# A two-layer hypergraph-convolution kernel: 2 KB transfer runs and a re-ordered first batch

## Chip, cores and metric

The kernel runs on all 8 cores of one Trainium2 chip, each core with its own 16 of the 128 graphs and its own copy of the weights; the cores exchange nothing. The metric is device time in microseconds of the slowest core. A core has the matmul engine TensorE (PE), VectorE (DVE), ScalarE (ACT), GpSimd (POOL), and SyncE (SP), which here only issues transfers. Each works through its own instruction list in order and waits on semaphores.

## What is computed

For each graph, with H = (adj != 0), 128 x 128, w = first row of adj, x 128 x 512:

```python
def hypergraph_conv(x, adj, W, b):
    H = (adj != 0).astype(x.dtype)
    w = adj.reshape(N, -1)[:, :C]
    xw = jnp.einsum('ncd,hd->nch', x, W)
    Dn = jnp.einsum('nce,ne->nc', H, w);  Dn = jnp.where(Dn > 0, 1.0 / Dn, 0.0)
    Be = H.sum(axis=1);                   Be = jnp.where(Be > 0, 1.0 / Be, 0.0)
    m = Be[:, :, None] * jnp.einsum('nce,nch->neh', H, xw)
    return Dn[:, :, None] * jnp.einsum('nce,neh->nch', H, m) + b

h = jax.nn.relu(hypergraph_conv(x, adj, W1, b1))      # W1: 1024 x 512
h = layer_norm(h, gamma, beta)                        # over 1024
y = hypergraph_conv(h, adj, W2, b2)                   # W2: 512 x 1024
out = _layernorm(x + (y + x))                         # over 512
```

All inputs are float32, x is (128, 128, 512), adj (128, 128, 128).

## The kernel before

The convolution is a product with one small operator per graph, G = D^-1 H B^-1 H^T. A core treats its 16 graphs in 4 batches of 4 (GB = 4), so that a tile has 4 x 128 = 512 columns. Per batch:

1. **Operator.** DVE makes H^T (ht_sb, L609), its degrees and their reciprocals (L614 to L620); beht_w = H^T scaled by them, two graphs on DVE (L623), two on ACT (L492), with a 129th column that holds w. PE multiplies both (L290): S in 128 columns, D in the 129th. DVE takes D through six small steps (L632 to L635) and scales S into g_sb (L643, four operations); PE transposes (L298), ACT copies to gt (L501).
2. **aggregate_x** (L310): four stripes `dt` of 128 features, each for 4 graphs, into two alternating banks p_at. Float32 products are made from high and low parts in a faster type: ACT writes the high part (ath, L513), DVE the low part (atl, L655). The same split is made of W1 (w1h L518 on ACT; w1l on DVE L650 for pieces 1 and 3, on POOL L952 for pieces 0 and 2), of W2 (w2h L522, w2l L660) and of gt (gth L509 on ACT, gtl L960 on POOL).
3. **hidden** (L318, L319, L323): 8 hidden tiles `ht` x 4 stripes x 3 terms (high x high, high x low, low x high), each a matmul of 512 columns, into three alternating banks p_main. ACT takes relu twice and squares (L527, L532, L536); DVE makes rl (L846) and the two running sums for the layer norm. The rings rr and rq have 4 places.
4. **project** (L445 to L447): for each graph 8 x 3 terms with W2, whose rows ACT and DVE have multiplied by gamma. The layer norm is applied after it: DVE's `centre` (L761) subtracts mean times cbb, `normalised` (L771) multiplies and adds wbb. cbb and wbb are made once, in batch 0: DVE sums gamma and beta times the W2 rows in 8 chained steps each (L666/L670, L676/L680), high and low parts are split (L579, L581 on ACT, L686 on DVE), and PE sums over partitions (column_sums L365/L367, weight_beta L373/L375); ACT copies (L583, L585).
5. **aggregate_y** (L402 to L405), then DVE adds the residual 2x + b2 (L802, residual made in L696) and takes statistics, POOL a power, ACT the last normalisation (L540), SP stores.

The work of batch b + 1's operator and x stripes is laid between the terms of batch b; the last graph's aggregate_y is done inside batch b + 1, after hidden tile 1. All of this order is written out by hand: `between_terms` and `body` on PE, `body` on ACT and DVE. In batch 0, PE computes tiles 0 and 1 together, stripe by stripe, in `first_hidden`; `keep_warm` issues matmuls on a tile of ones while PE has no data.

At the start SP issues in this order: adj of batch 0 in two halves (512 B runs), x of batch 0 (2 KB runs), four pieces of W1 (two hidden tiles each, 1 KB runs), three vectors in rows of 32 B, half of W2, adj of batch 1; and, when W1's pieces 0 and 1 are split, the other half of W2 and b2. ACT's order at the start is scale_edges(0), split_w1(0), copy_gt(0), split_w1(1), stripes 0 and 1, split_w1(2), stripe 2, split_w1(3), split_w2(0), stripe 3, split_w2(1) and (2), relu(0, 0).

Of the kernel before, what the change touches and what calls it, by code (L numbers as in the profile page):

```python
# [6 lines left out]
F32 = mybir.dt.float32  # L7
F32R = mybir.dt.float32r
ALU = mybir.AluOpType
# [16 lines left out]
def adj_resnorm_kernel(nc, x, adjt, w1t, b1, gamma, beta, w2t, b2, out):  # L26
# [6 lines left out]
    N, C, DI = x.shape  # L33
    DH = w1t.shape[1]
    assert C == P and N % GB == 0 and DI == COLS and w2t.shape == (DH, DI)
    NB = N // GB
    DT = DI // P
    HT = DH // P
    MAIN = 3
# [7 lines left out]
    W1_LOADS = HT // W1_TILES  # L47
    assert (HT + GB) % MAIN == 0 and HT == 8 and DT == 4 and GB == 4 and NB >= 3

    x_v = x.rearrange("(n g) c d -> n c g d", g=GB)  # L50
    adjt_v = adjt.rearrange("(n g) e c -> n e g c", g=GB)
    out_v = out.rearrange("(n g) c d -> n c g d", g=GB)
    w1_v = w1t.rearrange("(t p) h -> p t h", p=P)
    w2_v = w2t.rearrange("(t p) d -> p t d", p=P)

    with ExitStack() as ctx:
# [6 lines left out]
        def sem(name):  # L63
# [11 lines left out]
        b1c = sb("b1c", [P, HT])  # L75
        gammac = sb("gammac", [P, HT])
        betac = sb("betac", [P, HT])
# [7 lines left out]
        x_ring = [sb(f"x_sb{i}", [P, GB, DI]) for i in range(2)]  # L85
# [44 lines left out]
        s_and_d = [acc[:, :HALF * (P + 1)].rearrange("p (g c) -> p g c", g=HALF) for acc in (p_prep, p_stat)]  # L130
        halves = [slice(i * HALF, (i + 1) * HALF) for i in range(2)]
# [13 lines left out]
        w2_halves = x_ring[1], t_sb  # L145
# [9 lines left out]
        adj_loaded = [sem(f"adj_loaded{i}") for i in range(2)]  # L155
# [5 lines left out]
        w1l_ready = [sem(f"w1l_ready{i}") for i in range(W1_LOADS)]  # L161
        w2h_ready, w2l_ready = sem("w2h_ready"), sem("w2l_ready")
# [5 lines left out]
        s_done, gt_done, at_done = (sem(n) for n in ("s_done", "gt_done", "at_done"))  # L168
# [7 lines left out]
        ht_ready, w_ready, be_steps, beht_first_ready, d_steps, g_ready = (  # L176
            sem(n) for n in ("ht_ready", "w_ready", "be_steps", "beht_first_ready", "d_steps", "g_ready"))
# [14 lines left out]
        BE_STEPS, D_STEPS, VAR1_STEPS, SUM_STEPS = 6, 6, 6, HT - 1  # L192
# [16 lines left out]

        def batches(body):  # L210

            for b in range(NB):
                body(b, b == 0, b == NB - 1)


        @block.sync
        def _(sp):
            def load_adj(b):

                if b > 0:  # L220
                    sp.wait_ge(ht_ready, 2 * b)
                    sp.wait_ge(w_ready, b)
                for half, graphs in enumerate(halves):
# [776 lines left out]
```

## Time and profile before

| | us |
|---|---|
| median of 3 runs | 242.24 (241.41 to 263.72) |
| profiled execution | 242.22 |
| its span, slowest core (core 5) | 240.7 |
| spans of the 8 cores | 239.3 to 240.7 |

The span is the time from the first to the last instruction of a core; the profiled execution's time has some 1.5 us around it. Mean granted clock of PE is 0.97 to 0.99 on the cores. In the rows of the timeline, the first number is the start in us from the span's start, the second the length in us, then come engine, line and operation; a matmul's length overlaps that of the next one, so the distance of two starts is its cost. Times on a line with "x2" cover both instructions.

### The profile page before, as it was taken

Reading aid. Unit: us, or ns where it says so; the run is one execution under the profiler, and the core shown is the slowest. Engines: PE = TensorE matmul, PEld = TensorE weight load, DVE = VectorE, ACT = ScalarE, POOL = GpSimd, SP = SyncE. Lnnn points to the kernel's source line nnn. Section 1 sums busy time; section 2 is a strip of 40 time slices with the busy share of each in tenths; the row PEclk is TensorE's granted clock in tenths of the full one; section 3 lists DMA queues with packets and bytes.
Section 4 is the critical chain, followed back from the end, with each engine's and each line's share of the span. In section 5 each row is a group of like instructions: output and inputs, shape, how many; then the busy total and the mean of one; then the engine's idle time right before and its main releaser. Section 6 shows DMA issues by size and latency. Waiting matters only on the chain.

```text
span 240.7 us, 3843 instructions; the slowest of 8 cores (239.3 to 240.7 us)
## 1 busy us (share of the span) xinstructions
PE 223.5 (93%) x1065; PEld 184.4 (77%) x1065; DVE 182.7 (76%) x387; ACT 109.2 (45%) x180; POOL 36.5 (15%) x48
## 2 busy tenths in 40 slices
PE   7659999879989999999999999999999999999981
PEld 7558888658867788888888888888888888888770
DVE  3515999999899869994875579994885479757782
ACT  2156897912141597740222678630222777601221
POOL 1035021000201215000101322001021250001023
PEclk9968999999999999999999999999999999999998
DMA  5997501040000000830230004000000004000013
GB/s 74 275 267 223 170 1 44 10 168 0 0 0 3 0 1 11 247 138 0 62 116 0 0 3 170 6 1 4 0 0 0 3 1 174 0 3 0 0 53 123
DMA packets 10212, 14.15 MB, mean 59 GB/s; under 512 B 848, under 2 KB 4944, under 8 KB 10192
## 3 DMA queue, kind: packets, MB, share of 16 engines
q1 hardware_dynamic: 10192, 13.91, 18.8%
q8 instruction: 9, 0.15, 0.3%
q14 instruction: 11, 0.09, 0.1%
HBM read 9.71 MB, written 4.19 MB: 58 GB/s over the span
## 4 chain that ended last, share of the span: by engine, by line
PE 63%; DVE 16%; issue 9%; DMA 4%; ACT 4%; DVEq 1%; SPq 1%; POOLq 0%; POOL 0%; ACTq 0%
PE p_main L319 10%; PE p_main L318 10%; PE p_main L323 10%; PE p_main L445 6%; PE p_main L447 6%; PE p_main L446 6%; PE p_at L310 5%; DMA t_sb<-w1t 4%; DVE centred L670 2%; DVE ys L771 2%; PE p_stat L446 2%; PE p_stat L445 2%; PE p_stat L447 2%; DVE w2l L660 1%; PE p_agg L402 1%
## 5 line engine op out<-in xcount | busy, mean ns | idle before, releaser
L318 PE MATMUL p_main<-ath,w1h 128*128 128x512 f32 x128 | 51.6, 403 | 0.0
L319 PE MATMUL p_main<-ath,w1l 128*128 128x512 f32 x128 | 51.0, 398 | 0.0
L323 PE MATMUL p_main<-atl,w1h 128*128 128x512 f32 x128 | 50.1, 397 | 0.0
L445 PE MATMUL p_main<-w2h,rh 128*128 128x512 f32 x96 | 39.1, 408 | 0.9 <-DVE w2l L660 0.5
L447 PE MATMUL p_main<-w2h,rl 128*128 128x512 f32 x96 | 37.9, 395 | 0.0
L446 PE MATMUL p_main<-w2l,rh 128*128 128x512 f32 x96 | 37.8, 394 | 0.0
L846 DVE TENSOR_TENSOR rl<-rr,rh 128x512 fp32r<-128x512 f32 x32 | 22.3, 697 | 11.4 <-ACT rr L532 11.3
L323 PEld LDWEIGHTS p_main<-atl,w1h 128*128 128x128 f32 x128 | 24.4, 190 | 5.8
L318 PEld LDWEIGHTS p_main<-ath,w1h 128*128 128x128 f32 x128 | 24.4, 190 | 5.5
L319 PEld LDWEIGHTS p_main<-ath,w1l 128*128 128x128 f32 x128 | 24.4, 191 | 5.5
L592 ACT ACTIVATE yh<-ys 128x512 fp32r<-128x512 f32 x15 | 9.5, 632 | 40.7 <-DVE ys L771 40.7
L527 ACT ACTIVATE rh<-p_main,b1c 128x512 fp32r<-128x512 f32 x32 | 21.8, 680 | 11.0 <-PE p_main L323 10.9
L943 POOL TENSOR_TENSOR small<-small,neghalf 128x1 f32<-128x1 f32 x16 | 12.1, 755 | 84.6 <-DVE small L817 84.6
L513 ACT ACTIVATE ath<-p_at 128x512 fp32r<-128x512 f32 x16 | 9.5, 594 | 31.9 <-PE p_at L310 31.7
L310 PEld LDWEIGHTS p_at<-gt,x_sb 128*128 128x128 f32 x128 | 18.1, 209 | 6.4 <-issue 5.2
L310 PE MATMUL p_at<-gt,x_sb 128*128 128x128 f32 x128 | 18.6, 294 | 4.6 <-ACT gt L501 3.5
L445 PEld LDWEIGHTS p_main<-w2h,rh 128*128 128x128 f32 x96 | 18.1, 188 | 5.4 <-issue 1.7
L532 ACT ACTIVATE rr<-p_main,b1c 128x512 f32<-128x512 f32 x32 | 21.7, 679 | 0.0
L536 ACT ACTIVATE rq<-rr 128x512 f32<-128x512 f32 x32 | 20.2, 633 | 3.2 <-ACT rr L532 0.4
L447 PEld LDWEIGHTS p_main<-w2h,rl 128*128 128x128 f32 x96 | 18.0, 188 | 4.3
L446 PEld LDWEIGHTS p_main<-w2l,rh 128*128 128x128 f32 x96 | 18.1, 189 | 3.6
L540 ACT ACTIVATE t_sb<-t_sb,small 128x512 f32<-128x512 f32 x15 | 12.2, 810 | 15.8 <-POOL small L946 15.8
(124 smaller groups left out, 350.5 us busy)
## 6 DMA issues: line engine op xcount, KB each, us to landing
x_sb<-x SPq DMA_DIRECT2D x4, 1024.0 KB, 7.4
out<-t_sb SPq DMA_DIRECT2D x3, 1024.0 KB, 4.4
adjt_sb<-adjt SPq DMA_DIRECT2D x8, 128.0 KB, 3.5
t_sb<-w1t SPq DMA_DIRECT2D x2, 512.0 KB, 10.8
resid<-w1t SPq DMA_DIRECT2D x2, 512.0 KB, 12.6
x_sb<-w2t SPq DMA_DIRECT2D x1, 1024.0 KB, 9.6
t_sb<-w2t SPq DMA_DIRECT2D x1, 1024.0 KB, 6.9
out<-t_sb SPq DMA_DIRECT2D x4, 256.0 KB, 2.0
```

What stands on the lines that cost most here:

```text
L310: last = pe.matmul(p_at[dt % 2][:, g * P:(g + 1) * P], x_ring[b % 2][:, g, dt * P:(dt + 1) * P], gt[:, g], start=True, stop=True)
L318: pe.matmul(p_main[ht % MAIN][:], w1h[:, dt, cols], ath[:, dt], start=dt == 0, stop=False)
L319: pe.matmul(p_main[ht % MAIN][:], w1l[:, dt, cols], ath[:, dt], start=False, stop=False)
L323: last = pe.matmul(p_main[ht % MAIN][:], w1h[:, dt, cols], atl[:, dt], start=False, stop=dt == DT - 1)
L445: pe.matmul(acc, rh[:, ht, rows], w2h[:, ht, piece.cols], start=ht == 0, stop=False)
L446: pe.matmul(acc, rh[:, ht, rows], w2l[:, ht, piece.cols], start=False, stop=False)
L447: last = pe.matmul(acc, rl[:, ht, rows], w2h[:, ht, piece.cols], start=False, stop=ht == HT - 1)
L527: act.activation(rh[:, ht], p_main[ht % MAIN][:], ACT.Relu, bias=bias).then_inc(rh_ready, 1)
L532: act.activation(rr[:, ht % RS], p_main[ht % MAIN][:], ACT.Relu, bias=bias).then_inc(r_ready, 1)
L536: act.activation(rq[:, ht % RS], rr[:, ht % RS], ACT.Square).then_inc(q_ready, 1)
L540: act.activation(t_sb[:, g], t_sb[:, g], ACT.Identity, bias=bias2[:, g:g + 1], scale=rstd2[:, g:g + 1]).then_inc(norm_ready, 1)
L846: dve.tensor_tensor(rl[:, ht], rr[:, ht % RS], rh[:, ht].bitcast(F32), ALU.subtract)\
```

## The change

The host now hands every input over in the order in which it is loaded, so that each run is 2 KB: adj as (batch, partition, graph, column), x as (batch, stripe, partition, graph, column), W1 as (piece, half of the stripes, partition, stripe, 256 columns), W2 by tile. b1, gamma and beta are one array and one transfer of 96 B per partition. The output is written in the kernel's own order and permuted on the host.

At the start, x and W1's piece 0 come in halves by stripe (`load_first`), each with its own semaphores, and are split in halves, W1's piece 0 by ACT and DVE, no longer by POOL. D has matmuls of its own ahead of S in batch 0 (`first_degrees`, one column each). In every batch H^T is made by one DVE operation instead of two, and the chain of scales is one instead of two halves; ACT scales two of the four graphs of S, and after batch 0 all four of beht_w. W2's first splits on ACT stand behind all stripes. In batch 0's projection the next operator, its transposes, the statistics, the stripes of the next x and the aggregations have later places; the aggregations of graphs 2 and 3 are done inside batch 1.

The core of the diff (the index changes that follow from the new layouts are left out):

```diff
@@ SP
+            def load_first(half):
+                dts = halves[half]
+                sp.dma_start(x_ring[0][:, dts], x[0, dts].rearrange("t p g c -> p t g c"))\
+                  .then_inc(x_first_loaded[half], 16)
+                sp.dma_start(w1_stage[0][:, dts], w1t[0, half]).then_inc(w1_first_loaded[half], 16)
...
             load_adj(0)
-            load_x(0)
-            for i in range(W1_LOADS):
-                cols = slice(i * W1_TILES * P, (i + 1) * W1_TILES * P)
-                sp.dma_start(w1_stage[i], w1_v[:, :, cols]).then_inc(w1_loaded[i], 16)
-            for col, vec in ((b1c, b1), (gammac, gamma), (betac, beta)):
-                sp.dma_start(col[:], vec).then_inc(consts_loaded, 16)
+            for half in range(2):
+                load_first(half)
+            load_w1(1)
+            sp.dma_start(vectors_sb[:].rearrange("p v t -> p (v t)"), vectors).then_inc(consts_loaded, 16)
+            load_w1(2)
+            load_w1(3)
+            load_w2(0)
             load_adj(1)
@@ PE
+            def first_degrees():
+                pe.wait_ge(ht_ready, 1)
+                pe.wait_ge(w_ready, 1)
+                for g in range(GB):
+                    last = pe.matmul(first_d[:, g:g + 1], ht_sb[:, g], beht_w[:, g, P:], start=True, stop=True)
+                last.then_inc(first_d_done, 1)
...
-                if i == 0 and ht == (3 if first else 1) and not last_batch:
+                if (i, ht) == (1, 2) and first:
+                    operator(b + 1)
+                if (i, ht) == ((2, 0) if first else (0, 1)) and not last_batch:
                     transpose_operator(b + 1)
+                if (i, ht) == (2, 5) and first:
+                    aggregate_x(b + 1, 0)
+                if (i, ht) == (3, 3) and first:
+                    aggregate_x(b + 1, 2)
-                if (i, ht) == (1, 6 if first else 2):
+                if (i, ht) == ((2, 3) if first else (1, 2)):
                     statistics(b, last_batch)
-                if (i, ht) == (2, 1) and first:
+                if (i, ht) == (2, 4) and first:
                     column_sums()
-                if (i, ht) == (2, 5) and first:
+                if (i, ht) == (2, 7) and first:
                     weight_beta()
-                if (i, ht) == ((3, 2) if first else (2, 4 if last_batch else 3)):
+                if (i, ht) == ((3, 6) if first else (2, 4 if last_batch else 3)):
                     aggregate_y(b, of_batch[0])
-                if (i, ht) == (3, 6) and first:
-                    aggregate_y(b, of_batch[1])
...
-            keep_warm(11)
+            keep_warm(8)
+            first_degrees()
+            keep_warm(5)
             operator(0)
-            keep_warm(7)
+            keep_warm(3)
             pe.wait_ge(ident_ready, 1)
             transpose_operator(0)
+            keep_warm(2)
             first_hidden()
...
-                    if ht == 1:
+                    if ht == 0 and b == 1:
+                        aggregate_y(b - 1, pieces(b - 1)[-2])
+                    if ht == (2 if b == 1 else 1):
                         aggregate_y(b - 1, pieces(b - 1)[-1])
-                    if ht == (6 if first else 5) and not last_batch:
+                    if ht == 5 and not first and not last_batch:
                         operator(b + 1)
...
-                    if not last_batch:
+                    if first and i > 1:
+                        aggregate_x(b + 1, 2 * i - 3)
+                    elif not first and not last_batch:
                         aggregate_x(b + 1, i)
-                    if i == 2 and not first:
+                    if i == (3 if first else 2):
                         aggregate_y(b, of_batch[1])
@@ ACT, start
             scale_edges(0)
-            split_w1(0)
+            scale_last_graphs(0)
             copy_gt(0)
-            split_w1(1)
+            split_first_w1(0)
             split_at(0, 0)
             split_at(0, 1)
+            split_first_w1(1)
+            split_at(0, 2)
+            split_w1(1)
+            split_at(0, 3)
             split_w1(2)
-            split_at(0, 2)
             split_w1(3)
-            act.wait_ge(consts_loaded, 48)
+            act.wait_ge(consts_loaded, 16)
             split_w2(0)
-            split_at(0, 3)
             split_w2(1)
             split_w2(2)
@@ DVE, operator
+                last_graphs = halves[1]
+                dve.tensor_tensor(drec[:, last_graphs], drec[:, last_graphs], above[:, last_graphs], ALU.mult)
...
+                for g in range(HALF):
+                    last = dve.tensor_scalar(g_sb[:, g], s_and_d[0][:, g, :P], above[:, g:g + 1],
+                                             drec[:, g:g + 1], ALU.mult, ALU.mult)
@@ DVE, start
             scale_operator(0)
+            split_first_w1(0)
             split_at(0, 0)
             split_at(0, 1)
+            split_first_w1(1)
+            split_at(0, 2)
             split_w1(1)
-            split_at(0, 2)
-            dve.wait_ge(consts_loaded, 48)
-            add_gamma(0)
+            split_at(0, 3)
             split_w1(3)
-            split_at(0, 3)
-            for ht in range(1, HT // 2):
+            dve.wait_ge(consts_loaded, 16)
+            for ht in range(HT // 2):
                 add_gamma(ht)
-            beta_after = (0, 1, 3, 4)
+            beta_after = (2, 4, 5, 6)
@@ DVE, after the hidden tiles of batch 0
+                if first:
+                    edge_scales(b + 1)
                 sum_blocks(b, 0)
                 add_square(b, HT - 1)
                 sum_blocks(b, 1)
                 if first:
+                    scale_operator(b + 1)
                     for ht in range(HT // 2, HT):
                         add_gamma(ht)
-                    add_beta(4)
-                    add_beta(5)
+                    for ht in range(HT // 2, HT):
+                        add_beta(ht)
+                    split_sum(0)
                 first_norm(b)
                 if first:
-                    split_sum(0)
-                    add_beta(6)
-                    add_beta(7)
-                    residual(b, 0)
                     split_sum(1)
-                    residual(b, 1)
                 centre(b, of_batch[0])
-                residual(b, 2 if first else 3)
+                residual(b, 0 if first else 3)
...
-                    if first and i == 1:
-                        residual(b, GB - 1)
+                    if first and i < 3:
+                        residual(b, i + 1)
@@ POOL
-            for i in (0, 2):
...
+            pool.wait_ge(w1h_ready[2], 1)
+            pool.tensor_tensor(w1l[:, :, cols], w1_stage[2], w1h[:, :, cols].bitcast(F32), ALU.subtract)
```

## Rows read from the trace of the kernel before

**Rows 1.** The page: busy time of each engine, share of span, instructions

```profile
PE 223.5 (93%) x1065; PEld 184.4 (77%) x1065; DVE 182.7 (76%) x387; ACT 109.2 (45%) x180; POOL 36.5 (15%) x48
```

**Rows 2.** Stages: us, busy PE, PEld, DVE, ACT, POOL; PE clock, DMA share, GB/s

```profile
12.00:18.00 6.00, 3.52 (x17) 3.55 (x17) 0.67 (x1) 3.15 (x5) 2.36 (x1) 0.62 0.93 268
...
32.00:52.00 20.00, 18.01 (x82) 13.95 (x80) 19.89 (x46) 14.09 (x26) 2.57 (x1) 1.00 0.22 67
...
96.00:140.00 44.00, 44.00 (x215) 36.53 (x214) 32.69 (x68) 18.08 (x31) 4.45 (x7) 1.00 0.24 78
```

**Rows 3.** Chain of waits, start of the kernel: start us, us, what

```profile
2.55 10.38 DMA t_sb<-w1t
```

**Rows 4.** Timeline of the start: start us, us, engine, line, operation

```profile
6.81 0.48 DVE L623 TENSOR_SCALAR beht_w<-ht_sb,small 128x128 f32<-128x128 f32 x2
...
8.23 0.16 DVE L632 TENSOR_SCALAR small<-p_prep 128x2 f32<-128x2 f32 x1 [0.94 <-PE p_prep L290]
...
9.05 0.73 DVE L643 TENSOR_SCALAR g_sb<-p_prep,small 128x128 f32<-128x128 f32 x2
...
10.56 0.41 PE L298 MATMUL p_stat<-ident,g_sb 128*128 128x128 f32 x2 [0.21 <-DVE g_sb L643]
...
13.01 1.06 ACT L518 ACTIVATE w1h<-t_sb 128x1024 fp32r<-128x1024 f32 x1 [5.30 <-DMA t_sb<-w1t]
...
13.97 0.37 ACT L501 ACTIVATE gt<-p_prep 128x256 f32<-128x256 f32 x1
...
14.48 3.76 PE L310 MATMUL p_at<-gt,x_sb 128*128 128x128 f32 x16 [3.51 <-ACT gt L501]
...
17.89 0.77 PE L318 MATMUL p_main<-ath,w1h 128*128 128x512 f32 x1
```

**Rows 5.** Transfer view, packets of 2 to 9, 10 to 13, 15 to 19 us

```profile
DMA packets 923, 1.04 MB, mean 148 GB/s; under 512 B 32, under 2 KB 544, under 8 KB 923
...
DMA packets 1061, 1.09 MB, mean 363 GB/s; under 512 B 32, under 2 KB 1028, under 8 KB 1061
...
DMA packets 990, 0.85 MB, mean 213 GB/s; under 512 B 424, under 2 KB 735, under 8 KB 990
```

**Rows 6.** Timeline of PE, first stripe and fourth stripe of tile 0, batch 1

```profile
79.31 0.39 PE L318 MATMUL p_main<-ath,w1h 128*128 128x512 f32 x1
...
81.86 0.39 PE L323 MATMUL p_main<-atl,w1h 128*128 128x512 f32 x1
```

**Rows 7.** Timeline of DVE in the first batch

```profile
23.71 1.22 DVE L650 TENSOR_TENSOR w1l<-resid,w1h 128x1024 fp32r<-128x1024 f32 x1
...
27.82 0.69 DVE L846 TENSOR_TENSOR rl<-rr,rh 128x512 fp32r<-128x512 f32 x1
...
55.63 3.28 DVE L670 SCALAR_TENSOR_TENSOR centred<-t_sb,gammac,centred 128x512 f32<-128x512 f32 x4
...
66.11 0.74 DVE L761 SCALAR_TENSOR_TENSOR centred<-cbb,small,p_main 128x512 f32<-128x512 f32 x1
...
67.37 0.75 DVE L771 SCALAR_TENSOR_TENSOR ys<-centred,small,wbb 128x512 f32<-128x512 f32 x1
...
80.61 0.66 DVE L655 TENSOR_TENSOR atl<-p_at,ath 128x512 fp32r<-128x512 f32 x1
```

**Rows 8.** Timeline of POOL and DVE where both have work

```profile
14.21 2.36 POOL L952 TENSOR_TENSOR w1l<-t_sb,w1h 128x1024 fp32r<-128x1024 f32 x1 [12.46 <-ACT w1h L518]
...
19.64 1.22 DVE L650 TENSOR_TENSOR w1l<-t_sb,w1h 128x1024 fp32r<-128x1024 f32 x1
...
20.02 3.08 POOL L952 TENSOR_TENSOR w1l<-resid,w1h 128x1024 fp32r<-128x1024 f32 x1 [3.45 <-ACT w1h L518]
...
34.40 2.57 POOL L960 TENSOR_TENSOR gtl<-gt,gth 128x512 fp32r<-128x512 f32 x1 [11.30 <-ACT gth L509]
...
35.73 1.27 DVE L611 COPY beht_w<-adjt_sb 128x4 f32<-128x4 f32 x1
```

**Rows 9.** Stages of core 1, columns as in rows 2

```profile
48.50:52.00 3.50, 3.50 (x10) 2.09 (x9) 3.50 (x7) 0.13 (x1) 0.00 (x0) 0.57 0.25 72
```

More of the change, by code:

```diff
@@ L23, with adj_resnorm_kernel @@
 Piece = namedtuple("Piece", "n g cols halved y_acc agg_acc")
[L26 to L37, printed above, removed]
+def adj_resnorm_kernel(nc, x, adjt, w1t, vectors, w2t, b2, out):
+    NB, DT = x.shape[:2]
+    DI = DT * P
+    W1_LOADS, W1_COLS = w1t.shape[0], w1t.shape[4]
+    DH = W1_LOADS * W1_COLS
     HT = DH // P
+    assert x.shape == (NB, DT, P, GB, P) and adjt.shape == (NB, P, GB, P) and out.shape == (NB, P, GB, DI)
+    assert w1t.shape[1:4] == (2, P, DT // 2) and w2t.shape == (HT, P, DI) and vectors.shape == (P, 3 * HT)
     MAIN = 3
@@ L289, in operator @@
                         g = half * HALF + i
-                        last = pe.matmul(s_and_d[half][:, i], ht_sb[:, g], beht_w[:, g], start=True, stop=True)
+                        cols = slice(0, P if b == 0 else P + 1)
+                        last = pe.matmul(s_and_d[half][:, i, cols], ht_sb[:, g], beht_w[:, g, cols], start=True, stop=True)
                     last.then_inc(s_done, 1)
             def transpose_operator(b):
-                for half in range(2):
-                    pe.wait_ge(g_ready, 2 * b + half + 1)
+                for half, ready in enumerate((g_first_ready, g_last_ready)):
+                    pe.wait_ge(ready, b + 1)
                     for g in range(HALF):
@@ L513, in split_at, with split_first_w1 @@
                 act.activation(ath[:, dt], p_at[dt % 2][:], ACT.Copy).then_inc(ath_ready, 1)
+            def split_first_w1(half):
+                act.wait_ge(w1_first_loaded[half], 16)
+                dts = halves[half]
+                act.activation(w1h[:, dts, :W1_COLS], w1_stage[0][:, dts], ACT.Copy).then_inc(w1h_first_ready, 1)
             def split_w1(i):
@@ L850, in body @@
                         add_square(b, ht - 1)
-                    if ht == 1 and not first:
-                        before = pieces(b - 1)[-1]
-                        add_residual(b - 1, before)
-                        piece_statistics(before)
-                        graph_statistics(before)
-                        graph_variance(b - 1, GB - 1)
+                    if ht == 0 and b == 1:
+                        finish_graph(b - 1, pieces(b - 1)[-2])
+                    if ht == (2 if b == 1 else 1) and not first:
+                        finish_graph(b - 1, pieces(b - 1)[-1])
                     if first:
@@ L867, in body @@
                         residual(b, residual_after.index(ht))
+                if first:
+                    edge_scales(b + 1)
                 sum_blocks(b, 0)
@@ L966, in _ @@
             batches(body)
-_INS = ["x", "adjt", "w1t", "b1", "gamma", "beta", "w2t", "b2"]
+_INS = ["x", "adjt", "w1t", "vectors", "w2t", "b2"]
 def build_program(shapes):
```

214 lines of the change are left out of this document (131 added, 83 removed).

## Prediction

> **What bounds the kernel now.** I read the page first: TensorE (PE) is busy for 93% of the span, VectorE (DVE) for 76% [rows 1]. A busy PE would make it the bound everywhere, so the stages came next [rows 2]. From 96 to 140 us PE is busy in all 44.00 us at full clock: the later batches run at PE's pace, and nothing in the diff makes their work smaller. The first batch is different. From 12 to 18 us PE is busy for 3.52 of 6 us at a mean clock of 0.62, and from 32 to 52 us DVE is busy for 19.89 of 20 us while PE is not (18.01). So a gain can come only from the start and from the first batch, and there DVE is nearly full.
>
> The chain of waits puts the start down to the first W1 piece: issued at 2.55 us, it took 10.38, so it landed at 12.93 [rows 3]. The timeline shows the rest [rows 4]: ScalarE (ACT) splits it at 13.01; only behind it in ACT's order come the copies of the transposed operator (13.97), so PE aggregates x from 14.48 and starts on W1 at 17.89. The 3.76 us for two stripes of x are at the half clock of 1.2 GHz: PE had ended the transposes at 10.97 and then stood still. At full clock a stripe is then about 0.94 us.
>
> **The start.** Up to the first W1 matmul 0.26 MB of adj, 1.05 MB of x and 0.52 MB of W1 were needed, 1.84 MB in all. From 2 to 9 us the queue moved 1.04 MB, and from 10 to 13 us it ran at 363 GB/s [rows 5]. 1.84 MB are reached at 9.0 + 0.80/0.363 = 11.2 us and landed at 12.93: a lag of 1.7 us behind the mean bytes. The changed kernel needs adj and half of x and of the W1 piece: 0.26 + 0.52 + 0.26 = 1.04 MB, reached at 9.0. Adj is one transfer instead of two, so all behind it is issued up to 0.5 us earlier, which I take. First halves landed: 9.0 + 1.7 - 0.5 = 10.2 us (bounds: 9.5, if the lag shrinks with the pieces; 11.5, if the low early rate lasts).
>
> For the longer runs I count nothing more. Between 10 and 13 us 1028 of 1061 packets were under 2 KB, which are W1's runs of 1 KB, and they went at 363 GB/s [rows 5]. The Trainium skill ("DMA: Bandwidth & Descriptors", Specifications) puts line rate at 512 B and up: by that the new layout as such would bring nothing even for adj, whose runs were 512 B, where I had taken at most the 0.5. The slow 213 GB/s of 15 to 19 us held 424 packets under 512 B, mostly the three vector transfers with 128 rows of 32 B each; they are one transfer now.
>
> D ahead of S: between S and the scaled operator lay the six small steps on D, 8.23 to 9.05 us, and the four scalings of 0.36 each [rows 4]. The steps now lie under S, and ACT takes half of the scalings: 0.8 + 0.6 us less, with 0.2 back for a new product of two small tiles and the queue's turns. The transposes end at about 9.8 instead of 10.97, the first copy a little later, just ahead of the data at 10.2. So this is hidden, and its cover is worth 0.9 us: without it the copies would end at about 11.
>
> ACT now does the copies, then half the weight piece (half of 1.06 us, some 0.6), then the stripe (0.6). Stripe 0: 10.0 to 10.9; weights split by 10.9; stripe split by 11.5; first W1 matmul at about 11.7 us. PE starts 6.2 us earlier and, without the long idle, at full clock.
>
> **Where that goes.** After 11.7 PE does 12 matmuls of (81.86 - 79.31)/11 = 0.232 us [rows 6] and two stripes of 0.9 until the fourth stripe is there: 11.7 + 2.8 + 1.8 = 16.3. ACT then splits that stripe (to 17.1), W1 piece 2 (1.06, to 18.1) and piece 3 (to 19.2). DVE's part of piece 3, which opens an unbroken run of DVE work, was at 23.71 and can be at 19.2. The run from there to the first rl at 27.82 [rows 7] keeps its length of 4.1 us: plus 4.5.
>
> But GpSimd (POOL) keeps piece 2. It starts at 18.1 and takes 2.36 us when alone [rows 8], to 20.5. Two pairs of rows say that DVE and POOL exclude one another. POOL's split from 20.02 took 3.08 instead of 2.36 us, and DVE's L650 beside it ended at 20.86. And DVE's copy of 4 columns at 35.73 took 1.27 us, to 37.00, where POOL's gtl ended at 36.97. So DVE waits from 19.2 to 20.5: minus 1.3. The Trainium skill ("SBUF — State Buffer", SBUF: two separate sides) has a lock held for a whole instruction, also between a DVE operation with two SBUF inputs and a POOL operation that reads SBUF; by it the sum is the same 1.3. Could such operations overlap, it would be 1.3 better (rival A). gtl's own collision costs its 1.1 us before and after.
>
> DVE's work from the first rl to the first centre is 66.11 - 27.82 = 38.3 us [rows 7]. The next operator's scales are moved behind the hidden tiles, not removed; their halves go to ACT: two scalings of 0.48 together (0.4 net) and two of 0.73 together (0.64 net, 0.14 back for the product) [rows 4]: 0.9 less. Two residuals move from before the first centre to after it: no change in the sum.
>
> PE's new waits: the operator sits inside the second projection and waits for its edge scales, about 1 us; PE is ahead of DVE there, so the cover is DVE's own queue. The column sums need sum_low, which now stands behind eight gamma and beta steps of 0.8 us (four took 3.28 [rows 7]). From there PE needs 0.24 + 0.7 + 0.9 + 1.4 + 0.5 (a matmul, three terms, a stripe, six terms, weight_beta) and ACT 0.75 for wbb, 4.5 us. Until it wants wbb DVE has first_norm 1.5, the other low part 0.6, centre and residual 1.3: 3.4. So DVE waits 1.1, taken as 1.2: a new loss, that beta steps had filled before.
>
> From the first ys (67.37) to the last split of the next x (80.61, 0.66 long) DVE has the same steps but for the residuals moved there. PE used that split in the matmul at 81.86 [rows 6], 0.6 us after it was there; it will now be waiting for it: plus 0.6. One aggregation more is then still to do, three matmuls of 0.232: minus 0.7. The next x is loaded behind the same steps as before and wanted later: no cost. After that PE is the bound as before.
>
> **Sum**: 4.5 - 1.3 + 0.9 - 1.2 + 0.6 - 0.7 = 2.8. The profiled execution took 242.22 us in time for 240.7 of span, and the median of the runs is 242.24, so one base serves both: 242.2 - 2.8 = 239.4 us.
>
> **Rivals.**
> A. DVE and POOL overlap in the split of piece 3: 1.3 more, 238.1. For it: no row has DVE held up with two SBUF tensors as inputs, the one held up was a copy. Against: [rows 8].
> B. DVE is not the bound and PE keeps its start: 6.2, and PE's 1.99 us idle of 32 to 52, less 0.7: 7.5, 234.7 us. Against: 19.89 of 20 us busy, and little taken off DVE.
> C. The chain is later: the halves land at 11.5 instead of 10.2, or PE's waits drop its clock where PE matters, above all ahead of the last stripe's split of the second batch, where it may wait 3 to 4 us (estimate: four to five DVE steps more than PE has work). On core 1 a stretch after a wait ran 3.50 us at a mean clock of 0.57 [rows 9], hidden there under DVE. 3.5 x 0.43 = 1.5; each costs 1.3 to 1.5: 240.7 to 240.9.
> D. Slower: W2's first half. ACT's splits of it and DVE's gamma steps stand ahead of relu 0 and of rl 0. It lands when 0.26 + 1.05 + 2.10 + 0.01 + 1.05 = 4.47 MB are through: at 363 GB/s 8.5 + 3.43/0.363 + 1.7 = 19.7 us, early enough. At the 213 GB/s of 15 to 19 us it is 8.5 + 16.1 + 1.7 = 26.3; rl 0 is then at 26.3 + 2.9 = 29.2, 1.4 later than before, and with the terms behind it (0.9 - 1.2 + 0.6 - 0.7 = -0.4) the time is 244.0. It comes out slower once the half lands after about 24.5 us. Against: the small packets of that slow stretch are a third now.
>
> **How the numbers follow.** Forecast 0.42 (its own range 238.5 to 240.4), A 0.20, B 0.08, C 0.20, D 0.10. I predict 239.4. The range is 235.5 to 242.0: it leaves out B and D. 2% is 4.8 us, about what a measurement of this kernel can tell from no change: faster is under 237.4, which takes B, half of A, and an eighth of the forecast, rounded up for errors that add: 0.25. Slower by over 2% (247) needs D with a clock loss on top: 0.04. Within 2%: 0.71.
>
> **What would show it.** Stripe 0 near 10.0 us at full clock; first W1 matmul near 11.7; DVE's piece 3 starting when POOL's piece 2 ends, near 20.5; first rl near 24.6; first centre near 60.4; DVE waiting for wbb; PE waiting for the next batch's last stripe split, which ends near 78; later batches unchanged. It is wrong if PE is busy through the first projection, if W2's half lands after 22 us, or if the clock falls between 70 and 80 us.

## The result, and the profile after

The changed kernel takes 245.62 us in the median of 4 runs (245.50 to 245.69), where 239.4 was predicted. Against the kernel before on the same chip the ratio is 1.0158, with a 95% interval from 1.0132 to 1.0184: slower by 1.6%. The ratio compares the executions in the chip's fast state alone (241.41 and 242.24 us before); two more of before took 263.7 and 264.5 us in its slow state and are left out. The profiled executions took 245.66 us now and 242.22 before.

The spans of the cores are to be read first. Before they lay within 1.4 us of each other. Now they are a ladder:

```profile
core 3: 244.1 us, clock 0.977
...
core 4: 241.8 us, clock 0.970
core 5: 239.9 us, clock 0.988
```

The time is that of the slowest core, so two cores are shown from here on: core 5, whose start went as predicted, and core 3, the slowest. The page's totals, which are of core 3 and answer to [rows 1], say little: PE has 3.7 us more, and eight rows of matmuls more, which are D's.

```profile
PE 227.2 (93%) x1073; PEld 187.4 (77%) x1073; DVE 181.8 (74%) x363; ACT 113.2 (46%) x195; POOL 34.4 (14%) x47
```

The stages of core 5 that answer to [rows 2] (us, busy PE, PEld, DVE, ACT, POOL, PE clock, DMA share, GB/s). The later batches are as before, PE busy in 44.00 of 44 us; the first batch's middle is new, with 3.78 us of idle PE where 1.99 stood, and at a mean clock of 0.91:

```profile
32.00:52.00 20.00, 16.22 (x67) 12.64 (x66) 18.82 (x39) 8.72 (x18) 0.32 (x1) 0.91 0.18 61
96.00:140.00 44.00, 44.00 (x214) 36.44 (x214) 32.67 (x67) 20.09 (x35) 4.46 (x7) 1.00 0.16 61
```

**The start.** The timeline of core 5 answers to [rows 4]: D's products, S, the transposes, stripe 0 of x, the first product with W1. A plain float32 product leaves two rows, so D's four products are x8 and the five warming products between D and S are x10:

```profile
5.01 1.21 PE L300 MATMUL p_at<-beht_w,ht_sb 128*128 128x1 f32 x8
6.08 1.36 PE L293 MATMUL p_agg<-ones 128*128 128x128 f32 x10
...
7.28 0.61 PE L315 MATMUL p_prep<-beht_w,ht_sb 128*128 128x128 f32 x4
...
8.88 0.41 PE L323 MATMUL p_prep<-ident,g_sb 128*128 128x128 f32 x2
...
9.95 1.99 PE L339 MATMUL p_at<-gt,x_sb 128*128 128x128 f32 x16
...
11.88 0.47 PE L347 MATMUL p_main<-ath,w1h 128*128 128x512 f32 x1
```

The same of core 3. The ten warming rows between D and S take 2.48 us instead of 1.36, the first four of S 1.06 instead of 0.61, about twice as long: PE is at half pace there. S starts 1.6 us later, the transposes 2.6, the first W1 product 2.6:

```profile
5.02 1.71 PE L300 MATMUL p_at<-beht_w,ht_sb 128*128 128x1 f32 x8
...
6.59 2.48 PE L293 MATMUL p_agg<-ones 128*128 128x128 f32 x10
...
8.86 1.06 PE L315 MATMUL p_prep<-beht_w,ht_sb 128*128 128x128 f32 x4
...
11.48 0.38 PE L323 MATMUL p_prep<-ident,g_sb 128*128 128x128 f32 x2
...
14.46 0.47 PE L347 MATMUL p_main<-ath,w1h 128*128 128x512 f32 x1
```

POOL and DVE then exclude one another as [rows 8] had it. On core 3 DVE's piece 3 takes 2.59 us beside POOL's piece 2 and ends behind it, and the first rl follows at 27.40. (On core 5 DVE's piece starts at 19.36, POOL's at 18.46, and the first rl at 24.83.)

```profile
21.03 2.41 POOL L1034 TENSOR_TENSOR w1l<-resid,w1h 128x1024 fp32r<-128x1024 f32 x1 [19.27 <-ACT w1h L577]
...
21.93 2.59 DVE L723 TENSOR_TENSOR w1l<-resid,w1h 128x1024 fp32r<-128x1024 f32 x1 [1.20 <-ACT w1h L577]
...
27.40 0.69 DVE L930 TENSOR_TENSOR rl<-rr,rh 128x512 fp32r<-128x512 f32 x1
```

**The waits.** What PE waited for on core 3 from 30 to 105 us (us in total, times, longest); core 5 has the same five within 0.1 us:

```profile
PE p_main L479 <- DVE rl L930: 3.8, 2, 2.4
PE p_main L347 <- ACT ath L567: 2.1, 1, 2.1
PE p_main L352 <- DVE atl L728: 1.1, 1, 1.1
PE p_agg L397 <- DVE yl L759: 0.9, 1, 0.9
PE p_prep L315 <- ACT beht_w L536: 0.5, 1, 0.5
```

Two pieces of the timeline of core 3. First, the column sums: DVE makes the low part late, so PE's L397 is late, and with it all that stands behind it in PE's order up to L405 and ACT's copy to wbb; DVE's ys waits 1.62 us for that. From the first centre to the first ys it is 2.97 us, where [rows 7] has 1.26.

```profile
62.30 0.47 PE L397 MATMUL p_agg<-yl,ones_r 128*128 128x512 f32 x1 [0.90 <-DVE yl L759]
...
64.18 0.74 DVE L838 SCALAR_TENSOR_TENSOR centred<-cbb,small,p_main 128x512 f32<-128x512 f32 x1
...
66.30 0.60 ACT L650 ACTIVATE wbb<-p_prep 128x512 f32<-128x512 f32 x1 [1.25 <-PE p_prep L405]
67.15 0.75 DVE L848 SCALAR_TENSOR_TENSOR ys<-centred,small,wbb 128x512 f32<-128x512 f32 x1 [1.62 <-ACT wbb L650]
```

Second, the beginning of batch 1, which answers to [rows 6]. ACT's rounding of the last x stripe stands behind a normalisation that waits for POOL, and PE behind both. From 82.57 to 86.2 us the matmuls of 512 columns start 0.26 to 0.43 us apart instead of 0.23:

```profile
78.84 0.81 ACT L599 ACTIVATE t_sb<-t_sb,small 128x512 f32<-128x512 f32 x1 [1.73 <-POOL small L1029]
...
79.56 0.58 ACT L567 ACTIVATE ath<-p_at 128x512 fp32r<-128x512 f32 x1
...
80.28 0.47 PE L347 MATMUL p_main<-ath,w1h 128*128 128x512 f32 x1 [2.06 <-ACT ath L567]
...
81.22 0.66 DVE L728 TENSOR_TENSOR atl<-p_at,ath 128x512 fp32r<-128x512 f32 x1
...
82.03 0.47 PE L352 MATMUL p_main<-atl,w1h 128*128 128x512 f32 x1 [1.06 <-DVE atl L728]
...
82.83 0.63 PE L435 MATMUL p_agg<-yl,gth 128*128 128x512 f32 x1
83.26 0.63 PE L347 MATMUL p_main<-ath,w1h 128*128 128x512 f32 x1
```

The stages say why: the mean granted clock is 0.63 and 0.81 of full there, so for a part of both it stood at the lower of its two levels, 1.2 GHz; (0.37 + 0.19) x 3 = 1.7 us is an estimate of what that costs. It fell so on cores 0, 1, 3, 4 and 7. Cores 2, 5 and 6 had the same two waits and kept the full clock. On core 4 it fell already within the first wait, and the granted clock is 0.68, 0.50 and 0.68 in the three stages from 76 to 85 us (stages of core 3, columns as above):

```profile
79.00:82.00 3.00, 0.69 (x2) 0.30 (x3) 2.84 (x7) 1.76 (x3) 0.00 (x0) 1.00 0.00 0
82.00:85.00 3.00, 2.97 (x9) 2.34 (x10) 0.69 (x1) 1.33 (x3) 1.31 (x2) 0.63 0.00 0
85.00:88.00 3.00, 3.00 (x12) 2.43 (x11) 2.06 (x4) 1.62 (x4) 0.00 (x0) 0.81 0.00 0
```

Put side by side, with the same five marks in each timeline (us; "batch 2" is its first W1 product):

| | before, core 5 | after, core 5 | after, core 3 |
|---|---|---|---|
| first rl | 27.82 | 24.83 | 27.40 |
| first rl to first centre | 38.29 | 36.77 | 36.78 |
| first centre to first ys | 1.26 | 2.96 | 2.97 |
| first ys to last low part of x of batch 1 | 13.24 | 14.07 | 14.07 |
| from there to batch 2 | 51.31 | 52.44 | 53.98 |
| batch 2 | 131.92 | 131.07 | 135.20 |

From batch 2 to the end both kernels need 108.7 to 109.0 us on every core. (SP waits 2.1 to 2.2 us for its last store, where it waited 1.7 to 1.8; PE's part of the stretch is shorter by nearly as much.) So all of the loss lies ahead of batch 2: up to the first rl the slowest core gained 0.4 us, where 3.2 were expected, and from there to batch 2 it needs 3.7 more.

### The profile page after: what moved, and what is told of

It reads as the page before. It is cut to its first block, busy times and chain, and to the rows that moved or that the text cites. A ratio compares the mean times of both kernels' runs of the same rounds, so it can differ in the third digit from the quotient of the medians.

```text
span 244.1 us, 3848 instructions; the slowest of 8 cores (239.9 to 244.1 us)
## 1 busy us (share of the span) xinstructions
PE 227.2 (93%) x1073; PEld 187.4 (77%) x1073; DVE 181.8 (74%) x363; ACT 113.2 (46%) x195; POOL 34.4 (14%) x47
## 4 chain that ended last, share of the span: by engine, by line
PE 66%; DVE 16%; issue 10%; ACT 4%; DVEq 1%; POOLq 0%; POOL 0%; ACTq 0%
PE p_main L352 8%; PE p_main L347 8%; PE p_main L348 8%; PE p_main L479 7%; PE p_main L481 7%; PE p_main L480 6%; PE p_at L339 5%; PE p_agg L293 3%; DVE wbb L753 2%; DVE ys L848 2%; DVE sums L781 2%; PE p_stat L480 2%; PE p_stat L479 2%; PE p_stat L481 2%; ACT yh L657 1%
## 5 line engine op out<-in xcount | busy, mean ns | idle before, releaser
L479 PE MATMUL p_main<-w2h,rh 128*128 128x512 f32 x96 | 39.8, 415 | 3.8 <-DVE rl L930 3.8
L481 PE MATMUL p_main<-w2h,rl 128*128 128x512 f32 x96 | 38.6, 402 | 0.0
L480 PE MATMUL p_main<-w2l,rh 128*128 128x512 f32 x96 | 38.3, 399 | 0.0
L347 PEld LDWEIGHTS p_main<-ath,w1h 128*128 128x128 f32 x128 | 24.5, 191 | 8.7 <-issue 3.0
L348 PEld LDWEIGHTS p_main<-ath,w1l 128*128 128x128 f32 x128 | 24.5, 192 | 5.6
L586 ACT ACTIVATE rh<-p_main,vectors_sb 128x512 fp32r<-128x512 f32 x32 | 21.7, 679 | 9.5 <-PE p_main L352 9.4
L1026 POOL TENSOR_TENSOR small<-small,neghalf 128x1 f32<-128x1 f32 x16 | 11.6, 722 | 87.8 <-DVE small L894 87.8
L591 ACT ACTIVATE rr<-p_main,vectors_sb 128x512 f32<-128x512 f32 x32 | 21.7, 679 | 0.0
L567 ACT ACTIVATE ath<-p_at 128x512 fp32r<-128x512 f32 x16 | 9.5, 594 | 25.9 <-PE p_at L339 25.9
L480 PEld LDWEIGHTS p_main<-w2l,rh 128*128 128x128 f32 x96 | 18.6, 193 | 3.8
L339 PEld LDWEIGHTS p_at<-gt,x_sb 128*128 128x128 f32 x128 | 16.5, 191 | 1.3
L1044 POOL TENSOR_TENSOR small<-small,neghalf 128x4 f32<-128x4 f32 x4 | 4.4, 1110 | 88.3 <-DVE small L827 88.3
## 6 DMA issues: line engine op xcount, KB each, us to landing
resid<-w1t SPq DMA_DIRECT2D x2, 512.0 KB, 10.8
```

The costliest lines, as they stand in the source:

```text
L339: last = pe.matmul(p_at[dt % 2][:, g * P:(g + 1) * P], x_ring[b % 2][:, dt, g], gt[:, g], start=True, stop=True)
L347: pe.matmul(p_main[ht % MAIN][:], w1h[:, dt, cols], ath[:, dt], start=dt == 0, stop=False)
L348: pe.matmul(p_main[ht % MAIN][:], w1l[:, dt, cols], ath[:, dt], start=False, stop=False)
L479: pe.matmul(acc, rh[:, ht, rows], w2h[:, ht, piece.cols], start=ht == 0, stop=False)
L480: pe.matmul(acc, rh[:, ht, rows], w2l[:, ht, piece.cols], start=False, stop=False)
L481: last = pe.matmul(acc, rl[:, ht, rows], w2h[:, ht, piece.cols], start=False, stop=ht == HT - 1)
```

## The experiments

Theory: the start does what was predicted except on cores whose PE is still at half pace when S comes, and the later places cost 3 to 4.5 us through waits that they open and a fall of the clock. Rivals: the places cost little and the start is what fails; or DVE's chain alone decides, so that PE's waits and clock change nothing.

**The two halves of the change, each alone.** The new start with the old places (the new layouts, D ahead of S and the lighter chain of scales stay):

```diff
@@ PE, ACT and DVE of the changed kernel: places as before
-                if (i, ht) == (1, 2) and first:
-                    operator(b + 1)
...
+                if i == 0 and ht == (3 if first else 1) and not last_batch:
                     transpose_operator(b + 1)
...
-                if (i, ht) == (2, 4) and first:
+                if (i, ht) == (2, 1) and first:
                     column_sums()
```

> The changed kernel with the places of the next operator, the next x, the column sums and the aggregations put back to those of the kernel before; layouts, halves, D ahead of S and the start's order stay. Theory S (the later places cost the time; the start is a gain): the wait of 2.06 + 1.06 us ahead of the last x stripe of batch 1 is gone, time 239 to 241 us. Theory K (the start itself is the loss, since three cores run its matmuls at half pace and their first rl is only 0.4 us earlier than before): time 242 to 243 us, cores in two groups some 2.5 us apart. Were both small: as the changed kernel, 245.6.

Measured: 241.79 us (10 runs), ratio 0.9981 [0.9951, 1.0010], between the 239 to 241 of theory S and the 242 to 243 of theory K; the wait at the boundary is gone, as S had it, and one core lags the others by 1 to 2.5 us, as K had it. And the old start with the new places, the same edit the other way round:

> The kernel before with only the later places in batch 0. Theory S: 244 to 245.5 us, with PE waiting 2 to 3 us for the last x stripe of batch 1 and the clock at its lower level after that wait on most cores. Theory K: 242 to 243 us, the places alone cost nothing beyond 1 us.

Measured: 248.31 us (4 runs), ratio 1.0257 [1.0228, 1.0286], 2.8 us above the upper end of what theory S had. So the places alone cost 2.6%, and the start alone brings nothing that 10 runs resolve. The traces say more. With the start alone seven cores have their first rl at 24.5 to 24.9 us and spans of 236.9 to 238.3; one, core 7, has S at 8.86, its first rl at 27.15 and a span of 239.4, and it sets the time. In one of the ten executions no core lagged (spans of 237.0 to 237.7), and that one took 239.29 us. From first rl to batch 2 all eight need 103.3 to 103.5 us; the changed kernel needs 106.2 to 106.3 on cores 2, 5 and 6, which keep the clock there, and 107.7 to 108.0 on the others. The places therefore cost 2.9 us without and 4.3 to 4.6 with the fall of the clock. With the places alone it is worse, 108.1 to 110.7. The chain of scales is the heavier old one there (37.5 to 37.7 us from first rl to first centre, 36.3 to 36.8 in the changed kernel), and on five cores the clock falls behind the wait for the column sums too, so that first centre to first ys takes 4.3 to 4.6 us; on core 3 DVE's wait for wbb is 3.2 (its waits of PE, then its stages with PE alone):

```profile
PE p_agg L367 <- DVE yl L696: 2.5, 1, 2.5
...
PE p_main L318 <- ACT ath L521: 2.1, 1, 2.1
```

```profile
62.00:68.00 6.00, 4.48 (x17) 0.72 0.00 0
...
82.00:90.00 8.00, 5.84 (x18) 0.79 0.00 0
```

**The fall of the clock at the boundary.** PE's two waits in batch 1's first tile are filled with products of a tile of ones, which nothing reads:

```diff
+                    if (b, ht, dt) == (1, 0, DT - 1):
+                        pe.wait_ge(wbb_ready, 1)
+                        for _ in range(8):
+                            pe.matmul(p_prep[:, :P], ones[:], ones[:], start=True, stop=True)
...
+                    if (b, ht, dt) == (1, 0, DT - 1):
+                        for _ in range(4):
+                            pe.matmul(p_prep[:, :P], ones[:], ones[:], start=True, stop=True)
```

> The changed kernel with 8 and 4 matmuls on a tile of ones (0.247 us each at full clock) put where PE waits 2.06 and 1.06 us for the last x stripe of batch 1. They add no work beyond the wait. Theory C (the wait drops PE's clock on five of eight cores and the slow stretch costs them some 1.4 us): no granted clock below 1 between 76 and 88 us, the spans of those cores 1.2 to 1.5 us shorter, time 244.2 us. Theory W (the wait itself is the whole price, the clock counts for nothing): 245.6 us, or a little more.

Measured: 244.92 us (4 runs), ratio 1.0114 [1.0072, 1.0157]. The clock stays at 1.00 on every core (below: core 0, PE), and from the last low part of x to batch 2 it is 52.4 us on all eight cores, where four cores of the changed kernel had 54.0 and core 4 had 54.7. The fall is thus worth 1.55 us on those four and 2.25 on core 4. The time moved by less, 0.7 us between the medians and with intervals that overlap; 244.2 was expected. The profile shows where the rest went: its slowest core, core 1, has the first rl of core 3 above to the hundredth (27.40) and reaches batch 2 at 133.66 instead of 135.20, but it needs 110.1 us from there. SP waits 3.3 us there for the last store, 2.1 on core 3 of the changed kernel; cores 0 and 1 have it, the other six do not. Why a last store takes longer on some cores stays open; it takes up to 1.3 us more in several of the runs below, too.

```profile
79.00:82.00 3.00, 2.56 (x17) 1.00 0.00 0
82.00:85.00 3.00, 3.00 (x14) 1.00 0.00 0
```

The wait of SP for the last store, core 1 of this run (us in total, times, longest):

```profile
SPq L285 <- DMA out<-t_sb: 3.3, 1, 3.3
```

**The wait at the boundary.** The last x stripe is split earlier, ahead of the first normalisation on ACT and of the second residual addition on DVE:

```diff
@@ ACT and DVE
-                    if not last_batch and not (first and i == 0):
+                    if not last_batch and not (first and i in (0, 3)):
...
+                    if first and i == 2:
+                        split_at(b + 1, 3)
```

> The changed kernel with one more edit: the last x stripe of the second batch is split earlier, its rounding placed ahead of the first batch's first normalisation on ACT and its low part ahead of the second residual addition on DVE, so that both lie ahead of the boundary instead of behind it. Theory 'the boundary wait and the clock drop that follows it cost the slowest core': the waits of the aggregation for this stripe's high part (2.06 us) and low part (1.06 us) shrink to under 1 us together, no clock drop lies between 76 and 88 us, the stretch from the last low part of the stripe to the first product of batch 2 can no longer be compared as such, but batch 2 starts 2 to 3.5 us earlier on every core and the kernel takes 242 to 243.5 us. Rival 'DVE's chain is what decides and the aggregation only waits for it': the wait moves to the operator of batch 1 or to the residual, batch 2 starts within 0.7 us of where it did and the time is 245 to 246 us.

Measured: 243.46 us (241.84 to 244.44, 10 runs), ratio 1.0073 [1.0046, 1.0100]. The wait for ACT is gone, one of 1.2 us for DVE is left, and no clock falls at the boundary. From first rl to batch 2 it is 104.7 to 105.5 us on all cores, against 106.2 and 107.8. On cores with the same 36.8 us up to the first centre that is 0.8 from the wait, and 2.4 in all where the clock had fallen. The theory's time holds, at its upper edge; its 2 to 3.5 on every core was too much. These cores show one more thing. On cores 3, 5 and 6 the clock stayed full in the first projection, and from first rl to first centre they need 36.1 to 36.3; on the others it fell there and they need 36.6 to 36.8, with this wait of DVE (core 0, us in total, times, longest):

```profile
DVE small L699 <- PE p_prep L315: 0.6, 1, 0.6
```

PE is ahead of DVE in that stretch only until it computes the next operator at half clock. (On the three cores the clock had fallen at some 25.5 us instead, and this stretch shows no cost of it.)

**The start on cores at half pace.** Two edits: leave out the five warming products between D and S, or put D back into S's 129th column, with three warming products ahead of S and seven behind it.

```diff
             first_degrees()
-            keep_warm(5)
             operator(0)
```

> The changed kernel without the 5 matmuls on ones between D and S. On the three cores whose start is at half pace S then begins near 7.0 instead of 8.86 us. Theory K (these five matmuls hold S back on the slow cores): first rl on them 1.0 to 2.0 us earlier, slowest core 1 to 2 us shorter, time 244 us. Rival: with fewer matmuls PE comes to its full pace later, more cores run the transposes and the x stripes at half pace, time 246 us or more.

> The changed kernel with D back in S's 129th column in batch 0; 3 matmuls on ones ahead of S in place of 8 + 5, 7 behind it as in the kernel before. If D ahead of S is worth its 0.8 us of small steps: transposes 0.8 us later on the cores at full pace, time 246.4 us. If its four matmuls, which take 1.2 to 1.7 us of PE, cost more than they hide on the slow cores: S at 6.6 to 7.0 us on all cores, time 244.5 us.

Measured: 244.71 us, 1.0110 [1.0081, 1.0139], and 244.90 us, 1.0117 [1.0081, 1.0153] (4 runs each). Without the five, S starts at 6.4 to 6.8 us on all cores; those at half pace have their transposes at 9.7 to 9.9 instead of 10.8 to 11.5 and their first rl at 25.7 to 26.1 instead of 26.8 to 27.4. With D in S, transposes come at 9.1 to 9.9 and first rl at 25.0 to 25.9 on all cores. So five products meant to keep the clock up cost 1 us where it isn't up yet, and D ahead of S wins nothing for the latest core (26.1 us without the five, 25.9 with D in S); it helps only cores at full pace (24.2 to 25.2).

The traces bear on the cause of the half pace as well. The rows of S start 0.21 us apart at half pace and 0.11 at full. In the ten profiles with D ahead of S, 34 of 80 cores are at half pace when S starts. In the three with D in S (before, the places alone, and this one) it is 3 of 24, and two of these are at full pace before S ends; two more fell back within S. In the run with D in S all eight cores are at full pace by 7.1 us. So that cores start at half pace seems to be in part the work of the change itself. This is not shown: the run with D in S also has fewer warming products ahead of S, and no run changes D's products alone. S on a core at half pace without the five (core 1), and on one with D in S (core 0; it has 129 columns there):

```profile
7.67 1.06 PE L315 MATMUL p_stat<-beht_w,ht_sb 128*128 128x128 f32 x4
```

```profile
7.04 0.61 PE L307 MATMUL p_stat<-beht_w,ht_sb 128*128 128x129 f32 x4
```

The old places with the start without the five show it free of the rest:

> The new start with the places of the kernel before, and without the five warming matmuls between D and S. With those five it took 241.79 us, with its one slow-starting core at 239.4 us of span and the others at 236.9 to 238.3. Theory 'the slowest core is one whose TensorE is still at half pace at the start, and the warming matmuls between D and S make it later': the transposes of such cores come 1 us earlier, the spread of the cores shrinks and the time is 240.3 to 241.2 us. Rival 'the start is not what orders the cores': unchanged, 241.5 to 242.1 us.

Measured: 240.87 us (7 runs), ratio 0.9942 [0.9918, 0.9966], as the first theory had it: the latest first rl is 25.99 instead of 27.15, and the start of the change is a gain at last, of 0.6%.

**The lock, and DVE as the bound.** POOL's piece of W1 goes to DVE:

```diff
@@ DVE, start
+            split_w1(2)
...
@@ POOL
-            pool.wait_ge(w1h_ready[2], 1)
-            pool.tensor_tensor(w1l[:, :, cols], w1_stage[2], w1h[:, :, cols].bitcast(F32), ALU.subtract)
```

> The changed kernel with the low part of W1's piece 2 made by DVE instead of POOL. If DVE and POOL exclude one another (DVE's split of piece 3 took 2.59 instead of 1.22 us beside POOL): DVE is done with both 1.1 us earlier than with one, time 244.5 us. If they don't: 1.2 us more work on DVE's chain, 246.8 us.

Measured: 245.92 us, ratio 1.0149 [1.0100, 1.0198]. Both pieces now take 2.36 us on DVE together (the line below, core 0), and the first rl comes at 23.75 to 23.81 instead of 24.7 to 25.0 on cores 1, 6 and 7 at full pace: the lock's 1.1 us are real. (Core 2, at full pace too, has it at 24.81, as DVE waited 0.8 us for the first half of W2.) The time does not show it, and the expected 244.5 was missed; the slowest core of that profile had its first rl at 27.49.

```profile
20.78 2.36 DVE L723 TENSOR_TENSOR w1l<-resid,w1h 128x1024 fp32r<-128x1024 f32 x2 [0.26 <-ACT w1h L577]
```

Then the sums of W2 over gamma, eight DVE steps of 0.8 us, by 16 matmuls with ones instead:

```diff
@@ PE, behind the first graph's projection of each tile
+                        pe.matmul(p_agg[:], ones_r[:], w2h[:, ht], start=ht == 0, stop=False)
+                        last = pe.matmul(p_agg[:], ones_r[:], w2l[:, ht], start=False, stop=ht == HT - 1)
@@ DVE
-            for ht in range(HT // 2):
-                add_gamma(ht)
```

> The changed kernel with the sums over gamma times W2 made by PE, 16 matmuls of 512 columns on the split W2 inside the first projection, in place of eight chained steps and a split on DVE. If DVE's chain bounds the first batch (8 x 0.8 + 0.6 = 7.0 us less of it, of which the wait for wbb may take back 1 to 2): 239.5 to 241.5 us. If PE bounds it: 16 x 0.232 = 3.7 us more, less up to 3.8 us of waits for rl that it fills: 245.5 to 248 us.

Measured: 243.36 us (10 runs), ratio 1.0058 [1.0036, 1.0079], 2.3 us less than the change. That lies between the two expectations, 239.5 to 241.5 if DVE bounds the batch and 245.5 or more if PE does: DVE's busy time fell by 6.0 us, from 181.8 to 175.9, and a good third of it reached the end. Two cores at full pace have their first rl 1.1 us earlier (ACT's relu is next), one 2.2, those at half pace some 2.3, and the clock fell at the boundary on all eight cores, as PE waited there the same 2.1 us. The slowest core of the profile, core 2, was at full pace; its ACT waited 2.8 us for the first half of W2, and its first rl came at 25.64.

**Together.** The start without the five products, no POOL piece, gamma on PE, two scalings of the next operator back on DVE, once with the old places, once with the later places and the early split (there the scalings stay on ACT):

> The changed start with the places of before (as e1), without the five matmuls between D and S, POOL's W1 piece on DVE, two of beht_w's scalings back on DVE, and the gamma sums on PE. By the theory that DVE's chain and the slow start set the first batch: 1 us (short warm-up) + 1 us (POOL) + 2 us (gamma, as e3 against the changed kernel) under e1's 241.8: 238 us. If PE is the bound once the places are back: no better than 241 us.

> The changed kernel, later places and all, with everything that repaired one of its costs: the earlier split of the last x stripe, no warming matmuls between D and S, the low part of W1's third piece on DVE, and the sums of W2's columns by 16 TensorE matmuls. The same start with the places of the kernel before took 239.33 us. Theory 'the later places cost only through the waits that they open, which these edits close': 239 to 240 us, no more than 0.5 us from that kernel. Rival 'the places cost by themselves, by what they push into the stretch behind the first batch': 240.5 to 242.5 us, and the difference lies between the first low part of the result of batch 0's hidden layer and the first product of batch 2.

Measured: 239.33 us (4 runs), ratio 0.9885 [0.9858, 0.9911], with spans of 235.9 to 237.6; and 239.48 us (8 runs), ratio 0.9907 [0.9878, 0.9936]. Both beat both kernels; 238 was expected of the first, 239 to 240 of the second. The second took all later places, and its time can't be told from the first: nearly all that the places cost are their waits, and most of that can be won back. Nor do the places bring anything then. From first rl to batch 2 the first needs 103.8 to 104.2 us, the second 104.0 to 104.7 on six cores and 105.6 on cores 0 and 2. These two are at full pace from the start, and on them the transfers are the next limit: ACT waits 2.0 and 2.6 us for the first half of W2, PE 2.3 and 2.9 behind it, and the clock falls. Core 2, the slowest of that profile:

```profile
21.52 1.94 ACT L576 ACTIVATE w2h<-x_sb,vectors_sb 128x512 fp32r<-128x512 f32 x3 [2.64 <-DMA x_sb<-w2t]
24.75 0.47 PE L346 MATMUL p_main<-ath,w1h 128*128 128x512 f32 x1 [2.89 <-ACT rr L586]
```

No run has the new layouts alone, so what the 2 KB runs are worth stays open.

## Why the prediction was wrong, by its steps

**Right.** Stripe 0 near 10.0 at full clock (9.95 on core 5), first W1 product near 11.7 (11.88), DVE's piece 3 held until POOL's piece 2 ended (predicted 20.5; 20.86), first rl near 24.6 (24.83), W2's first half in time, DVE waiting for wbb, PE waiting for the last stripe's split, later batches unchanged; all of this on core 5. Rivals A and B fell. So did D as a price, though on core 4 W2's first half was there only at 21.27 us, between D's two estimates, and ACT waited 1.95 for it. The first centre came at 61.60 instead of 60.4 and the split ended at 79.3 instead of near 78, by the terms below. The Trainium skill ("SBUF — State Buffer", SBUF: two separate sides) has the lock held for a whole instruction; the trace agrees, 2.59 us for an operation that took 1.22 before [rows 8].

**Failed: 4.5 - 1.3 for the start, as a gain of the kernel.** It was worked out for one trace in which PE ran at full pace from 6.6 us on, and used for the slowest core. Of eight cores three started at half pace, with first rl at 26.8 to 27.4, a gain of 0.4 to 1.0 on 27.82. Before, this lateness was covered: core 7 of before has S at 7.63 and its transposes at 11.71, 1.7 later than core 5 (9.97), and both then waited for W1 until 13. The change took away that cover, W1's landing, and put D and five warming products ahead of S, whose price nearly doubles at half pace (1.36 to 2.48 us); and half pace at S came on more cores with it. "This is hidden" held for cores at full pace alone; it should have been asked what the same row is on the other seven.

**Mis-sized: - 1.2 for wbb.** The gap from first centre to first ys grew by 1.7 (2.97 less 1.26). The order of the mechanism was right.

**Mis-sized: 0.9 for DVE's lighter work.** Predicted was 38.3 less 0.9 less two residuals of 0.7, 36.0. It came to 36.1 to 36.3 on the cores that kept their clock (core 4 of the changed kernel, three cores of the early split), and to 36.7 or 36.8 on the rest, where PE's waits for rl of 1.44 and 2.34 us were followed by half clock, and the operator then held DVE up for 0.6. The start alone, with the residuals in their old place, has 37.5 to 37.7, 0.6 to 0.8 less than core 5 before. The two residuals, 1.4 us by the prediction, made the stretch behind the first ys only 0.8 longer. The step "PE is ahead of DVE there, so the cover is DVE's own queue" failed.

**Failed: + 0.6 - 0.7 for the boundary.** The stretch from the last low part to batch 2 was to grow by 0.1 us; it grew by 1.1 without and 2.7 with the fall of the clock. The split is used 0.8 us after its start where it was 1.25, so 0.45 of the 0.6 came; against it stand 0.7 for the expected aggregation, 0.5 for a wait that was not seen (L315 for ACT's scaled edge weights, at 99.9 us), 1.55 for the clock, and 0.4 that were not traced. The wait of 3.1 us itself was priced: rival C's "3 to 4 us", followed by its clock loss of 1.5. The wait came to 2.06 and 1.06 us and the loss to 1.55. What was wrong was to give it 0.20 and to price it against a core that otherwise gained 2.8. On core 3 the sum is 0.4 for the start, 1.5 to the first centre, - 1.7, - 0.8 (first ys to last split, residuals among it), - 1.1 and - 1.55: - 3.3, and batch 2 came 3.28 us later.

## What to carry to other kernels

A time on eight cores is that of the slowest: read a step's rows on every core before calling it covered, since a cover such as a late transfer also hides that the cores differ, and a change that removes it pays for the slowest of them. An operation moved later opens waits on engines that were ahead; add them up as gaps in PE's work, with what the clock costs behind them, and not only as lost time on the bound engine. Warming products ahead of work that is already due were paid at nearly twice the price on the cores that were at half pace, and those are the ones that set the time. And read the end of every core as well: a last store that took 1.2 us longer hid most of what an edit had won.

## What the runs showed of the hardware

Under the same instructions PE reaches full pace at different times on different cores of one run: ten warming rows from about 6.1 us took 1.36 us on core 5; from 6.59 they took 2.48 on core 3, whose S was also slow. The granted clock's column doesn't show it: it has 1.00 for core 3 from 6.5 to 9.5 us with 15 PE records, and 1.00 for core 5 with 27 in the same stretch. The trace's first record of the clock is at 11.1 us on core 3 and at 5.6 on core 5, and the column has 1.00 ahead of it. At the start the spacing of equal matmuls is the better witness. Core 3, then core 5:

```profile
6.50:9.50 3.00, 3.00 (x15) 1.00 0.59 184
...
6.50:9.50 3.00, 3.00 (x27) 1.00 1.03 309
```

And the same two waits, 2.06 and 1.04 to 1.06 us with two matmuls between them, were followed by half clock on four cores and by full clock on three; on core 4 the clock fell within the first. Which of them it hits differed from kernel to kernel, and all eight had it when gamma moved to PE. The Trainium skill ("TensorE: Matmul & The Clock Gate", HAM oscillation — how this bites in real kernels) has waits between groups of matmuls throw PE back to half clock; the trace agrees, at 1.55 us on four cores and 2.25 on core 4.
